# Laying x out by blocks in device memory, ahead of the loads that read it

### What is the reference?

```python
h = x                                            # (B, 39, 16)
for i, (W, b) in enumerate(zip(Ws, bs)):         # three layers, 128 outputs each
    z = einsum('bfd,bgd->bfgd', x, h)            # h has 39 rows, then 64, then 64
    cur = relu(einsum('bfgd,fgl->bld', z, W.reshape(39, h.shape[1], 128)) + b[None, :, None])
    if i != 2:
        h, direct = cur[:, :64], cur[:, 64:]
    else:
        direct = cur
    outs.append(direct)
return concatenate(outs, axis=1).sum(-1)         # (B, 256)
```

### Which lines change?

The doubled copy `x2` of the whole of x goes. In its place each block is laid out in memory by five transfers: once by even and odd fields (`x_halves`) and once with its first 20 fields repeated (`x_pairs`). Blocks 0 and 1 are laid out at the start, blocks 2 and 3 after the weights, and then block v+4 in period v. The loads of `x_bc` read four tiles of 2 KB from one run of 8 KB; `x_f` and `x_g` are one transfer each instead of three, the latter with runs of 14 KB over 117 partitions. The rows of the first layer's operand are numbered field by field, so ScalarE's queue first brings the first layer's weights into that order in memory. All transfers of x are issued by SyncE. At the start SyncE's order is: layouts of blocks 0 and 1, first-layer operand of block 0, weights of the second layer and `x_bc` of block 0, weights of the third layer, layouts of blocks 2 and 3, first-layer operand of block 1, `x_bc` of block 1. The staged weights lie at the end of the second `x_bc` buffer, so its first two groups wait for no weight, and the second layer waits for its own whole weights alone.

```diff
-        x2 = nc.dram_tensor("x2", (X2_ROWS, B * D), fp32, kind="Internal").ap()
+        x_halves = nc.dram_tensor("x_halves", (NBLK, 2, T1, NCOL), fp32, kind="Internal").ap()
+        w0_rows = nc.dram_tensor("w0_rows", (2, F, KS * T0, L), fp32, kind="Internal").ap()
+        x_pairs = nc.dram_tensor("x_pairs", (NBLK, PAIR_ROWS, NCOL), fp32, kind="Internal").ap()
...
+        def lay_out(queue, b, par):
+            cols = x_t[:, bass.ds(b * NCOL, NCOL)]
+            for to, rows in ((x_halves[bass.ds(b, 1), 0, :, :], cols[0:F:2, :]),
+                             (x_halves[bass.ds(b, 1), 1, 0:T1 - 1, :], cols[1:F:2, :]),
+                             (x_halves[bass.ds(b, 1), 1, T1 - 1:T1, :], cols[F - 1:F, :]),
+                             (x_pairs[bass.ds(b, 1), 0:F, :], cols),
+                             (x_pairs[bass.ds(b, 1), F:PAIR_ROWS, :], cols[0:PAIR_ROWS - F, :])):
+                queue.dma_start(to[0], rows).then_inc(laid_out[par], 16)
...
+        def load_x(queue, b, par, g, halves=(0, 1)):
+            for half in halves:
+                rows = x_halves[bass.ds(b, 1), half, GROUP * g:GROUP * (g + 1), :]
+                queue.dma_start(x_bc[64 * half:64 * half + 64, par, GROUP * g:GROUP * (g + 1), :],
+                                rows.to_broadcast([64, GROUP, NCOL])).then_inc(x_loaded[g][par], 16)
...
+        def load_x_pairs(queue, b):
+            rows = x_pairs[bass.ds(b, 1), :, :]
+            queue.dma_start(x_f[:, :], bass.AP(tensor=rows.tensor, offset=rows.offset,
+                                               ap=[[NCOL, F], [0, KS], [1, NCOL]])).then_inc(x_f_loaded, 16)
+            queue.dma_start(x_g[:, :, :], bass.AP(tensor=rows.tensor, offset=rows.offset,
+                                                  ap=[[NCOL, F], [T0 * NCOL, KS], [1, T0 * NCOL]])
+                            ).then_inc(x_g_loaded, 16)
...
         def sp_period(sp, p):
+            if more:
+                sp.wait_ge(laid_out[p.par], layouts(p.half + 1))
+            if not p.known or p.v + LAYOUT_AHEAD < NBLK:
+                lay_out(sp, p.v + LAYOUT_AHEAD, p.par)
             if first:
                 sp.wait_ge(z_made, upto(p, last_of(p, 0, 0)))
                 load_x_pairs(sp, 1)
+                for g in range(NGROUP):
+                    if weights_in(g):
+                        sp.wait_ge(w_low, weights_in(g))
+                    load_x(sp, 1, 1, g)
...
         def _(sp):
-            sp.wait_ge(x2_made[0], 32)
+            lay_out(sp, 0, 0)
+            lay_out(sp, 1, 1)
+            sp.wait_ge(laid_out[0], layouts(0))
             load_x_pairs(sp, 0)
...
+            load_w(sp, 1, True)
+            load_x(sp, 0, 0, 0)
+            load_w(sp, 1, False)
+            for g in range(1, NGROUP):
                 load_x(sp, 0, 0, g)
...
-            sp.wait_ge(w_low, 3)
-            for g in range(NGROUP):
-                load_x(sp, 1, 1, g)
+            load_w(sp, 2, True)
+            load_w(sp, 2, False)
+            sp.wait_ge(laid_out[1], layouts(0))
+            for b in (2, 3):
+                lay_out(sp, b, b % 2)
...
-                        pe.wait_ge(w_f_loaded, 16 * (len(runs(WHOLE_TILES[1])) + len(runs(WHOLE_TILES[2]))))
+                        pe.wait_ge(w_f_loaded[1], 16 * len(runs(WHOLE_TILES[1])))
...
-            make_x2(act, 0)
-            act.dma_start(stage0, w0a_d).then_inc(w0_loaded, 16)
-            act.dma_start(stage0_b, w0b_d).then_inc(w0_loaded, 16)
+            for n, w in enumerate((w0a_d, w0b_d)):
+                for j in range(KS):
+                    act.dma_start(w0_rows[n, :, j:KS * T0:KS, :], w[j * F:(j + 1) * F, :, :]).then_inc(w0_laid_out, 16)
+            act.wait_ge(w0_laid_out, 32 * KS)
+            for n, to in enumerate((stage0, stage0_b)):
+                act.dma_start(to, w0_rows[n].rearrange("f (j t) l -> (f j) t l", j=KS)).then_inc(w0_loaded, 16)
...
-            for n in range(1, len(X2_CUTS) - 1):
-                make_x2(act, n)
```

More of the change, by code:

```diff
@@ L17 @@
 T0 = 7
-K0_LAST = (20 - KS * (T0 - 1)) * F
 T1 = (F + 1) // 2
@@ L37 @@
 NA = 3
-X2_ROWS = 59
-X2_CUTS = [0, 2 * NCOL, 4 * NCOL, NBLK * NCOL]
+PAIR_ROWS = 59
+LAYOUT_DMAS = 5
+LAYOUT_AHEAD = 4
 @dataclass(frozen=True)
@@ L206, in build, with weights_in @@
         stage = x_bc[:, 1, :, :].rearrange("p t n -> p (t n)")
-        at_b, at_1 = T0 * L, 2 * T0 * L
-        at_2 = at_1 + len(SPLIT_TILES[1]) * L
-        stage0 = stage[0:P0, 0:at_b].rearrange("p (t l) -> p t l", l=L)
+        at_2 = T1 * NCOL - len(SPLIT_TILES[2]) * L
+        at_1 = at_2 - len(SPLIT_TILES[1]) * L
+        at_b = at_1 - T0 * L
+        at_a = at_b - T0 * L
+        stage0 = stage[0:P0, at_a:at_b].rearrange("p (t l) -> p t l", l=L)
         stage0_b = stage[0:P0, at_b:at_1].rearrange("p (t l) -> p t l", l=L)
         stage12 = {1: stage[:, at_1:at_2].rearrange("p (t l) -> p t l", l=L),
-                   2: stage[:, at_2:at_2 + len(SPLIT_TILES[2]) * L].rearrange("p (t l) -> p t l", l=L)}
+                   2: stage[:, at_2:T1 * NCOL].rearrange("p (t l) -> p t l", l=L)}
+        def weights_in(g):
+            end = GROUP * (g + 1) * NCOL
+            return 3 if end > at_2 else 2 if end > at_1 else 1 if end > at_a else 0
         acc = [ctx.enter_context(nc.psum_tensor(f"acc{i}", [128, NCOL], fp32)) for i in range(2)]
@@ L218, in build @@
         z_psum = ctx.enter_context(nc.psum_tensor("z_psum", [128, 2, NCOL], fp32))
+        w0_laid_out = sem("w0_laid_out")
         w0_loaded, w1_loaded, w2_loaded = sem("w0_loaded"), sem("w1_loaded"), sem("w2_loaded")
-        w_f_loaded, bias_loaded = sem("w_f_loaded"), sem("bias_loaded")
+        w_f_loaded, bias_loaded = [None, sem("w1_f_loaded"), sem("w2_f_loaded")], sem("bias_loaded")
         w0_summed, w_high, w_low = sem("w0_summed"), sem("w_high"), sem("w_low")
-        x2_made = [sem(f"x2_made{i}") for i in range(len(X2_CUTS) - 1)]
+        laid_out = [sem("laid_out_even"), sem("laid_out_odd")]
         x_loaded = [[sem(f"x_loaded{g}_{i}") for i in range(2)] for g in range(NGROUP)]
@@ L243, in k_rows @@
         def k_rows(s, t):
[L244 to L272, removed]
+            return 128 if s.layer else P0
+        def lay_out(queue, b, par):
[6 more added lines that the diff above has]
+                queue.dma_start(to[0], rows).then_inc(laid_out[par], 16)
@@ new lines, in layouts, with x_count @@
+        def layouts(half):
+            return 16 * LAYOUT_DMAS * (half + 1)
+        def load_x(queue, b, par, g, halves=(0, 1)):
[3 more added lines that the diff above has]
+                                rows.to_broadcast([64, GROUP, NCOL])).then_inc(x_loaded[g][par], 16)
+        def x_count(half):
+            return 32 * (half + 1)
@@ L274, in sp_period, with load_w @@
+        def load_w(queue, n, split):
+            tiles = (SPLIT_TILES if split else WHOLE_TILES)[n]
+            done = ([None, w1_loaded, w2_loaded] if split else w_f_loaded)[n]
+            for lo, hi in runs(tiles):
+                at = tiles.index(lo)
+                to = stage12[n] if split else w_f[n]
+                queue.dma_start(to[:, at:at + hi - lo, :], [None, w1_d, w2_d][n][:, lo:hi, :]).then_inc(done, 16)
         def sp_period(sp, p):
             first, last = p.known and p.v == 0, p.known and p.v == NBLK - 1
-            if first:
-                sp.wait_ge(x2_made[1], 32)
@@ L278, in sp_period @@
-            if not (p.known and p.v < 2):
-                sp.wait_ge(x2_made[2], 32)
+            more = not p.known or p.v + 2 < NBLK
+            if more:
+                sp.wait_ge(laid_out[p.par], layouts(p.half + 1))
+            if not p.known or p.v + LAYOUT_AHEAD < NBLK:
+                lay_out(sp, p.v + LAYOUT_AHEAD, p.par)
             if first:
@@ L287, in sp_period @@
                     load_x(sp, p.v + 1, 1 - p.par, g)
-            if not p.known or p.v + 2 < NBLK:
+            if more:
                 sp.wait_ge(z_made, upto(p, last_of(p, 0, 1)))
@@ L301, in _ @@
         def _(sp):
-            sp.wait_ge(x2_made[0], 32)
+            lay_out(sp, 0, 0)
+            lay_out(sp, 1, 1)
+            sp.wait_ge(laid_out[0], layouts(0))
             load_x_pairs(sp, 0)
[L304 to L309, removed]
-            for g in range(NGROUP):
-                load_x(sp, 0, 0, g)
[L312 to L317, removed]
-            sp.wait_ge(w_low, 3)
-            for g in range(NGROUP):
-                load_x(sp, 1, 1, g)
+            load_w(sp, 1, True)
+            load_x(sp, 0, 0, 0)
+            load_w(sp, 1, False)
+            for g in range(1, NGROUP):
+                load_x(sp, 0, 0, g)
+            load_w(sp, 2, True)
[3 more added lines that the diff above has]
+                lay_out(sp, b, b % 2)
             for v in range(2):
                 sp_period(sp, Period(v, 0, v))
-            with sp.Fori(1, NBLK // 2 - 1) as i:
+            with sp.Fori(1, NBLK // 2 - 2) as i:
                 for par in range(2):
```

(9 more changed lines are left out.)

### What did one profiled run look like?

How to read it: one execution, slowest core, us unless ns; L and a number is a source line. 1 busy time by engine, 2 the same in 40 slices (tenths; PEclk the granted TensorE clock), 3 DMA queues, 4 the chain that set the end, 5 groups by cost and what they waited for, 6 DMA issues and landing times.

```text
span 2569.0 us, 34013 instructions
## 1 busy us (share of the span) xinstructions
PE 2283.3 (89%) x8256; PEld 1537.8 (60%) x8256; DVE 2020.2 (79%) x1222; ACT 1479.7 (58%) x1670; POOL 2128.9 (83%) x900
## 2 busy tenths in 40 slices
PE   1389999999999999999999999999999999999998
PEld 0256666666666666666666666666666666666665
DVE  2288888888888888888887887887887887887886
ACT  1156556656656656656556556655655656656655
POOL 0188888888888888888888888888888888888888
PEclk8699999999999999999999999999999999999999
DMA  8799999999999999999999999999999999999991
GB/s 241 156 171 184 189 188 186 187 188 186 189 189 186 187 189 186 189 184 190 190 185 187 189 185 190 185 185 188 188 177 188 203 179 180 188 183 190 196 189 34
DMA packets 261172, 471.77 MB, mean 184 GB/s; under 512 B 35407, under 2 KB 36303, under 8 KB 261039
## 3 DMA queue, kind: packets, MB, share of 16 engines
q1 hardware_dynamic: 260160, 463.02, 96.9%
q10 hardware_dynamic: 997, 8.57, 0.9%
HBM read 469.42 MB, written 9.83 MB: 187 GB/s over the span
## 4 chain that ended last, share of the span: by engine, by line
DVE 35%; PE 19%; issue 16%; ACT 15%; POOL 9%; SPq 3%; DMA 2%; DVEq 1%; ACTq 0%; POOLq 0%
DVE z L565 26%; ACT z_h L448 12%; POOL z_l L575 9%; PE acc L356 8%; PE acc L363 6%; DVE z_l L575 6%; PE acc L377 5%; DVE z_psum L565 3%; ACT h L453 3%; SPq L251 2%; DMA x_g<-x 1%; DMA x_bc<-in_W 1%; ACT direct L457 0%; DVEq L539 0%; ACTq L446 0%
## 5 line engine op out<-in xcount | busy, mean ns | idle before, releaser
L575 POOL TENSOR_TENSOR z_l<-z,z_h 128x1024 fp32r<-128x1024 f32 (+1 forms) x896 | 2128.7, 2402 | 435.8 <-ACT z_h L448 428.2
L565 DVE TENSOR_TENSOR z<-x_bc,h 128x2048 f32<-128x2048 f32 x576 | 1309.0, 2282 | 334.2 <-PE acc L377 182.2
L448 ACT ACTIVATE z_h<-z 128x1024 fp32r<-128x1024 f32 (+1 forms) x896 | 920.6, 1055 | 899.5 <-DVE z L565 897.9
L363 PE MATMUL acc<-z_h,w_h 128*128 128x512 f32 (+2 forms) x2240 | 903.5, 403 | 281.1 <-ACT z_h L448 240.9
L363 PE MATMUL acc<-z_h,w_l 128*128 128x512 f32 (+2 forms) x2240 | 887.2, 396 | 0.0
L377 PE MATMUL acc<-z_l,w_h 128*128 128x512 f32 (+2 forms) x2240 | 842.1, 455 | 1.3 <-POOL z_l L575 1.3
L356 PE MATMUL acc<-z,w_f 128*128 128x512 f32 (+1 forms) x1536 | 722.5, 593 | 0.0
L363 PEld LDWEIGHTS acc<-z_h,w_h 128*128 128x128 f32 (+2 forms) x2240 | 422.0, 188 | 435.0 <-ACT z_h L448 260.4
L377 PEld LDWEIGHTS acc<-z_l,w_h 128*128 128x128 f32 (+2 forms) x2240 | 412.8, 189 | 278.0 <-POOL z_l L575 113.8
L363 PEld LDWEIGHTS acc<-z_h,w_l 128*128 128x128 f32 (+2 forms) x2240 | 423.0, 189 | 94.9
L356 PEld LDWEIGHTS acc<-z,w_f 128*128 128x128 f32 (+1 forms) x1536 | 290.7, 189 | 219.6 <-issue 185.0
(11 more groups left out here) (13 smaller groups left out, 57.2 us busy)
## 6 DMA issues: line engine op xcount, KB each, us to landing
x_bc<-in_x_t SPq DMA_DIRECT2D x576, 512.0 KB, 19.3
x_g<-x SPq DMA_DIRECT2D x192, 546.0 KB
x_bc<-in_x_t SPq DMA_DIRECT2D x64, 384.0 KB, 10.0
x_f<-in_x_t SPq DMA_DIRECT2D x192, 78.0 KB
x_bc<-in_x_t SPq DMA_DIRECT2D x64, 128.0 KB, 10.5
x<-in_x_t ACTq DMA_DIRECT2D x1, 4680.0 KB
x<-in_x_t ACTq DMA_DIRECT2D x1, 2400.0 KB
out_y<-y_sum SPq DMA_DIRECT2D x128, 16.0 KB, 16.9
```

The source lines that it names most:

```text
L363: m = nc.tensor.matmul(a[:, :], part[s.layer][0:k, w, :], z_h[0:k, slot, j, :], start=t == 0 and part is w_h, stop=False)
L448: nc.scalar.activation(z_h[0:r, slot, 0:n, :], z_of(s)[0:r, 0:n, :], ACT.Copy).then_inc(zh_made, 1)
L565: nc.vector.tensor_tensor(out, in0, in1, ALU.mult).then_inc(z_made, len(mine))
L575: engine.tensor_tensor(z_l[0:r, lo, 0:n, :], z_of(s)[0:r, 0:n, :], z_h[0:r, hi, 0:n, :], ALU.subtract).then_inc(done, 1)
```

### What were the times without the change?

| | |
|---|---|
| median time of 3 runs | 2569.28 us (2568.36 to 2569.77) |
| the profiled execution: its time, its span | 2570.84 us, 2569.0 us |
| TensorE matmul busy | 2283.3 us (89%) |
| GpSimd busy | 2128.9 us (83%) |
| VectorE busy | 2020.2 us (79%) |
| ScalarE busy | 1479.7 us (58%) |
| moved by DMA | 471.77 MB, mean 184 GB/s |
| DMA packets | 261172, of which 261039 under 8 KB |

### What was expected?

The prediction took the loop as bound by computation, only just, and the start by transfers. Zero from the loop and 55 us from block 1's earlier first-layer operand gave 2514 us, 8 times in 10 between 2494 and 2538.

### What happened to the run time?

The edit saved 1.8% of the run time.

The changed kernel takes 2522.07 us (median of 4 runs, 2521.01 to 2524.27) against 2568.82 us for the kernel before (4 runs, 2568.30 to 2569.77). The ratio is 0.9819, 95% interval 0.9802 to 0.9836: 46.75 us less.

A forecast was written before the change was run, and what follows sets the result against it.

The forecast's parts named there:

- The loop is not bound by transfers: Loop, 400 to 1200 us: bound by computation, TensorE busy 92.5%; longer runs and fewer transfers gain zero there.
- The start is bound by transfers, through that operand: First 150 us: 99.6 us lost, through the third layer's staged weights (81.85 us), then block 1's first-layer operand (126.4 us).
- Block 1's broadcasts, put behind the operand: Start: block 1's broadcasts, now behind its first-layer operand, land while block 1's first products are made.
- Taking the copy off the engines helps, though another queue issues it: Start: removing the copy of the whole of x is part of bringing block 1's operand 56 us earlier.
- with about 8 us for the layouts it lands near 70 us: Start: block 1's operand lands near 70 us instead of 126.4, from 62 us of bytes plus about 8 for layouts.
- the sum of 11.6 MB: Start: bytes on the new queue up to and with block 1's operand, 62 us at 187 GB/s.
- The way to the other side: Loop: layouts add about 0.2 MB to 7.2 MB a block, making it transfer-bound; 96 us more, about 2610 us; slower 0.11.

### Why was the prediction nearly right, and where it fell short?

The forecast was 2514 us (2494 to 2538), 55 us faster; the measured time is 2522.07 us, 46.75 us faster.

**Main cause.** The change gains at the start alone. It removes two loads that stood before block 1's first-layer operand on the DMA engines: the doubled copy of the whole of x (about 7.7 MB) and block 1's own broadcasts (5.2 MB), the latter together with a wait of SyncE for the split weights. The first product that uses this operand starts at 77.64 us instead of 126.52, and from there to the end the two kernels take the same 2442.3 and 2442.5 us. Neither load alone is the cause. The new order, put into the kernel before with the copy kept, gained 25.5 us. The changed kernel with the old order, so without the copy and with long runs, gained 26.3 us. The changed kernel with the copy put back as traffic that nothing reads lost 23.0 us. Long runs for the broadcasts count for little: without them the product starts at 78.33 us. The new order also let the operand pass SyncE's wait for the split weights (15.4 us in the kernel before) and freed the second layer from the third layer's weights; these were not priced apart from the 5.2 MB.

**The loop is not bound by transfers: right.** The forecast put the worth of longer runs and fewer transfers in the loop at zero, because VectorE's waits there name TensorE and GpSimd (and, third, ScalarE) and no transfer. From 400 to 1200 us TensorE is busy 740.18 us after and 740.13 before, though the DMA share fell from 1.01 to 0.83. With the broadcasts read in runs of 2 KB again, and every layout still made, the kernel took 2524.94 us, 2.9 us more than the changed one. The runs of 14 KB of the first-layer operand were not tried apart.

**The start is bound by transfers, through that operand: right.** Over seven kernels the operand's first use moves from 126.52 to 65.91 us, and the rest of the span stays between 2442.2 and 2447.5 us. What the forecast did not see is that ScalarE carries this wait into block 0: it copies the first part of the operand before it rounds the last products of block 0's second layer, and TensorE stood 25.36 us for those roundings before and 15.89 us after. Block 1's broadcasts, put behind the operand, landed in time, as forecast: from 60 to 100 us VectorE waits for none of them in the changed kernel.

**Taking the copy off the engines helps, though another queue issues it: right.** It is issued by ScalarE, the operand by SyncE, yet the copy put back made the operand 21.6 us later. That is less than its bytes would say: 7.7 MB at 187 GB/s are 41 us, but with the copy the engines moved 231 GB/s over the first 100 us, without it 205. The Trainium skill, "DMA: Bandwidth & Descriptors", section "Issuing engines are not separate DMA queues", says that transfers started by different engines run on the same 16 DMA engines and interleave there. The trace agrees, with these 21.6 us.

**The step that fell short: "with about 8 us for the layouts it lands near 70 us".** It counted the layouts as 8 us in all, about what the issues for blocks 0 and 1 took at the beginning (0.75 to 8.68 us), and the rest as bytes at 187 GB/s. Bytes were not the limit at the end of that stretch. SyncE lays out blocks 2 and 3 ahead of the operand, waits for block 2's layout until 59.74 us, issues five more layout transfers, and gives out the operand only from 63.50 us; from 60 to 65 us the DMA engines move 47 GB/s. So the operand came at 77.64 us, 7.6 us behind the forecast, and the gain fell 8 us short of 55. With the operand issued ahead of these layouts, and nothing else changed, it was used at 65.91 us, even before the 70 forecast. There two errors of the sum met, which is luck: the engines moved 217 GB/s over the first 65 us of that run, not 187, and the sum of 11.6 MB left out some 1.7 MB, the first-layer weights that ScalarE's queue first lays out in memory and then loads. That reorder took 2519.96 us, only 2.1 us less than the changed kernel; its profiled execution was 6.5 us shorter. The wait for the layout then stood ahead of block 1's broadcasts (issued from 70.61 us instead of 65.28), and VectorE stood 3.2 us for transfers, which is part of what was given back; where the rest went is open. So the late operand and its cause are shown; that a better order would bring the 8 us is not.

**The way to the other side: its ceiling did not hold.** It feared that layouts would overload engines that were "already full" by a share of 1.01, and took 187 GB/s for all that they can move (7.4 MB at that rate are 39.6 us a block; the forecast has 39.7). The changed kernel's loop moved 193 GB/s at a share of 0.83, and with runs of 2 KB for the broadcasts and all layouts made 193 at 0.89, so there was room for the layouts. Whether the kernel before had any room with its own transfers is not shown, and one run speaks against much of it: with the new start order alone, which keeps those transfers, SyncE took 26.03 us to issue ten broadcasts (7.07 us in the changed kernel), and the engines moved little more than 187 GB/s over 100 us (stretch, length, busy us and instructions of TensorE, its weight loads, VectorE, ScalarE and GpSimd, granted clock, DMA share, GB/s):

```profile
50.00:100.00 50.00, 22.91 (x56) 15.14 (x56) 22.24 (x13) 15.91 (x18) 14.13 (x6) 0.64 1.04 189
100.00:150.00 50.00, 46.97 (x162) 31.14 (x162) 38.24 (x25) 29.48 (x35) 39.87 (x17) 0.96 1.00 191
```

So the fear failed because the new transfers take less of the engines' time per byte, not because a share of 1 means nothing. The Trainium skill, "Perfetto Trace Analysis", section "Identifying the Most-Contended Engine", advises judging DMA by HBM utilization and not by occupancy, since 16 engines make occupancy misleading. Share and bytes part in this case too: the share fell from 1.01 to 0.83 while the rate rose from 187 to 193 GB/s.

### What carries over to other kernels?

When a loop waits for computation, look at what stands ahead of the first block's and the second block's operands on the DMA engines: bytes there that nobody needs yet, from whichever queue, can be time at the end. Here 7.7 MB of copy cost 23.0 us, and the old order, with 5.2 MB of broadcasts ahead, 21.1 us. Follow one product, the first that the start holds back, through both traces; if the span less its start stays the same, its start is the whole story. Look also for an engine that waits for the next block's operand while it still owes work to this one, as ScalarE does here. And when work is cut into pieces that are made ahead, put the wait for a later block's piece behind the transfers that an earlier block needs, and then check what that wait holds back in its new place.

### What did the runs show that was not expected?

The share of the DMA engines in the loop fell in two steps: 1.01 at 187 GB/s before, 0.89 at 193 with the broadcasts still in runs of 2 KB, 0.83 at 193 with runs of 8 KB. Two thirds of the relief (0.12 of 0.18) thus came without the broadcasts' long runs, although the broadcasts are 5.2 of some 7.2 MB of a block; the first-layer operand in one transfer with runs of 14 KB is the likely source, but it was not run alone.

Issuing a transfer is itself held up when much is outstanding: in the changed kernel SyncE spent 14.05 us on three weight transfers (from 29.65 us), while the two transfers of the operand took 0.86 and 0.83 us from 63.50 us, when the engines moved 47 GB/s. The same two, issued at 44.16 us right behind those weights in the run with the operand ahead of the layouts, took 3.38 and 2.34 us, while the engines moved 223 GB/s (40 to 50 us).
